# Another order of the FFN layers' instructions in the second plan of an eight-core kernel

## The chip, the cores and the metric

The kernel runs on all eight cores of one Trainium2 chip, with one program and different inputs on each core. The metric is the device time of the slowest core, in microseconds. Each of the four sequences of the batch is split over two cores: the even one runs the first plan (tiles 0 to 4 of the sequence), the odd one the second plan (tiles 5 to 7, for which it also needs parts of the tiles before them). The cores exchange nothing.

## The reference

The change touches only the last of four parts, a stack of six layers (DEPTH) of windowed attention and a gated feed-forward network. Cut to what matters:

```
for i in range(DEPTH):
    x = attn_layer(shift_tokens(x), Wqkv[i], q_scale[i], k_scale[i], Wo[i]) + x
    x = ffn_layer(shift_tokens(x), ln_g[i], ln_b[i], W1[i], b1[i], W2[i], b2[i]) + x

attn_layer: q, k, v = split(x @ Wqkv); q, k = l2norm(q)*qs, l2norm(k)*ksc; rotary on q and k
            softmax of 8*q@k within a window of 32 and the 32 tokens before it, @ v, @ Wo
ffn_layer:  layer norm of x; a, gate = split(xn @ W1 + b1); (a * gelu(gate)) @ W2 + b2
```

There are 16 heads of 64; a tile is 128 tokens of 128 channels, and q, k and v of a tile are 128x1024 each. All of it is float32.

## The kernel before

The first two parts (a global attention and its quantized linear layer, then a recurrent attention) fill a core up to about 445 us on core 5; the FFN part, `l1_ffn_phase`, runs from there to 1065 us, and a short store phase ends the program.

**Plans and steps.** A `Plan` lists steps (layer, tile, whole). The second plan has 27: five each in layers 0, 1 and 2 and four each in layers 3, 4 and 5. Step 10 (layer 2, tile 3) is not whole: only its k and v are computed. `plan.source(n)` is the step of the layer before that makes the input of step n: for five-step layers n - 5, for four-step layers n - 4.

**A software pipeline written out by hand.** Every engine runs `for n in range(-4, N + 6)` over one function, `first_part(n)` for the first plan and `second_part(n)` for the second. Each lists calls such as `project_q(n + 2, 0)`, guarded by `whole` or `real` of that step. The second argument is the half: 512 of the 1024 columns, or 8 of 16 heads. The order of the calls is the order of the instructions on the engine, as each engine works in order; across engines every call waits on semaphores for its inputs and for the buffers that it overwrites. So moving a call moves its waits with it.

**What one step does**, by engine and line:

- PE: `project` (L1703) multiplies a tile of XA by Wqkv into PR, one half at a time, for q, k and v in turn. PR's half is free when ACT and DVE have read the one before. `turn_q`, `turn_k` (L1719, into PS), `turn_o` (into PR) and `turn_p` (L1758, into PT1) are transposes. `scores` (L1740, L1745), `values` (L1774), `output` (L1785, by Wo into PM), `turn_xf` (L1790), `turn_xn` (L1796), `gate` and `linear` (L1800), `narrow` (L1818).
- DVE: `tables` (L1935, at the first step of a layer), `rotate_q` and `rotate_k` (L1945, L1946), `norm_q`, `norm_k` (L1962), `norm_x` (L1972 to L1975), `roots_floor`, `roots_shift`, `roots_guess` (the start of one inverse square root for q, k and x together), `roots_done` (a wait for POOL's `refine`), `normalize_x` (L2006), `scale_q` (L1994), `scale_k` (L1999), `maxima` (L2014, L2015), `add_up` (L2020), `invert` (L2024), `divide` (L2030), `output` (L2037, writes XB), `gated` (L2044), `add` (L2054, writes XA for the next layer).
- ACT: `square` (L1539, of q and k), `take_v`, `take_qT`, `take_kT`, `take_oT`, `take_p`, `take_xn` (copies out of PSUM, L1553 to L1588), `exps` (L1579) and `gelu` (L1595), each with a table load ahead of it, and `weights` (DMA issues for a later layer).
- POOL: `add` (L1458, the second term of the rotation), `refine` (L1473 to L1482, ten small operations, then a semaphore) and once `clear_v2` (L1492).
- SP: for each whole step ten copies of V into V2, which `values` reads.

In the second plan the first half of q and k is rotated by DVE and then squared by ACT, the second half squared and then rotated, so that only one of them reads a half of PR at a time.

**The cycle through a layer.** `project_q` of a step waits for `add` of its source step (semaphore `xa_kept`), and `refine` takes in the sums of q and k of one step and the layer norm of the step three before it. normalize_x, turn_xn, take_xn, gate, gelu, linear, gated, narrow and add are the FFN of a step, one after the other and each on another engine than the one before.

## Time and profile before

| | us |
|---|---|
| time, median of 3 (lowest to highest) | 1072.27 (1071.6 to 1092.26) |
| the profiled execution | 1072.84 |
| its span (core 5, the slowest) | 1071.0 |
| even cores (0, 2, 4, 6) | 1046.3 to 1047.9 |
| odd cores (1, 3, 5, 7) | 1067.6 to 1071.0 |

Share of the span of core 5 in which each engine is busy, over the whole program: PE 80%, DVE 79%, ACT 57%, POOL 31%; the DMA queues moved 47 GB/s on average. The page's chain of waits covers only the store phase, so for the FFN part the timeline has to be read: one line for each group of instructions, with the idle time of the engine ahead of it and what ended it. PE there is a matmul, PEld the weight load that overlaps it; ends of matmuls are modelled.

### The profile page before, as it was taken

How to read it: one execution, taken by the hardware profiler on the slowest of the kernel's cores; microseconds unless marked ns; L12 is line 12 of the kernel's file. 1: busy time of each engine (PE TensorE's matmuls, PEld its weight loads, DVE VectorE, ACT ScalarE, POOL GpSimd, SP SyncE). 2: the span in 40 equal slices, each digit the busy share in tenths (PEclk: the TensorE clock that was granted, in tenths of full speed). 3: DMA queues.
4: the chain of work that ended last, by engine and by line, in shares of the span. 5: the costliest groups of instructions: out<-in, count | busy, mean ns of one | idle time of the engine just before them, and what ended most of it. 6: DMA issues, size and time to landing. Idle time of an engine off the chain costs nothing. (4 is left out here: it accounts for less than half of the span.)

```text
span 1071.0 us, 24924 instructions; the slowest of 8 cores (1046.3 to 1071.0 us)
## 1 busy us (share of the span) xinstructions
PE 855.2 (80%) x9825; PEld 571.0 (53%) x9825; DVE 841.3 (79%) x1791; ACT 613.5 (57%) x1123; POOL 337.4 (31%) x610
## 2 busy tenths in 40 slices
PE   1768887878859888467989999789888898889874
PEld 0314655555644566235656666555565566555663
DVE  7978888889336686666889989779987988888862
ACT  1645777777826652144666666465665656666651
POOL 7068800000002321264234323424322333223410
PEclk9999999999969998688999999899999999999995
DMA  7500000000000000211211251043214311521110
GB/s 170 143 2 1 3 2 2 2 2 2 3 3 1 1 2 1 100 42 43 68 50 41 70 144 45 5 119 76 61 46 129 84 41 46 149 64 41 41 41 8
DMA packets 35253, 50.74 MB, mean 47 GB/s; under 512 B 6960, under 2 KB 19502, under 8 KB 34350
## 3 DMA queue, kind: packets, MB, share of 16 engines
q1 hardware_dynamic: 28358, 38.46, 14.7%
q10 hardware_dynamic: 6760, 10.48, 3.2%
q8 instruction: 84, 1.38, 0.5%
q14 instruction: 51, 0.42, 0.1%
HBM read 21.45 MB, written 0.20 MB: 20 GB/s over the span
## 5 line engine op out<-in xcount | busy, mean ns | idle before, releaser
L1703 PE MATMUL PR<-Wqkv,XA 128*128 128x512 f32 x320 | 181.3, 651 | 42.8 <-issue 12.8
L819 DVE TENSOR_REDUCE mxh<-pS 128x1 f32<-128x512 f32 x256 | 159.1, 682 | 21.7 <-PE pS L610 17.1
L513 ACT ACTIVATE PT<-pE 128x512 f32<-128x512 f32 x256 | 135.1, 604 | 36.1 <-PE pE L623 35.2
L1458 POOL TENSOR_TENSOR qc<-qc,t2q 128x512 f32<-128x512 f32 x52 | 65.1, 1272 | 275.6 <-DVE t2q L1946 269.5
L623 PE MATMUL pE<-qTe,kT 64*128 64x128 bf16 x1024 | 84.0, 225 | 7.5 <-ACT PT L513 7.1
L1703 PEld LDWEIGHTS PR<-Wqkv,XA 128*128 128x128 f32 x320 | 50.1, 196 | 69.9 <-issue 57.2
L1945 DVE TENSOR_TENSOR qc<-PR,t_cos_q 128x512 f32<-128x512 f32 x52 | 35.9, 691 | 46.8 <-ACT sqa L1539 31.8
L1458 POOL TENSOR_TENSOR kc<-kc,t2k 128x512 f32<-128x512 f32 x54 | 69.6, 1309 | 6.5 <-POOL rr L1482 6.4
L1579 ACT ACTIVATE E<-E 128x512 f32<-128x512 f32 x52 | 32.8, 630 | 66.4 <-DVE E L2015 66.4
L635 PE MATMUL pO<-PT,Vaug 128*9 128x128 f32 x2048 | 70.6, 282 | 0.0
L1569 ACT ACTIVATE kT<-PS 64x512 f32<-64x512 f32 x108 | 63.7, 590 | 5.3 <-PE PS L1719 2.4
L610 PE MATMUL pS<-kT,qTm 64*128 64x512 bf16 x128 | 48.8, 446 | 22.2 <-DVE mxh L819 16.8
L1774 PE MATMUL PO<-V,TP 128*32 128x128 f32 x1664 | 57.1, 278 | 11.0 <-POOL V L1492 7.2
L623 PEld LDWEIGHTS pE<-qTe,kT 64*128 64x128 bf16 x1024 | 57.9, 97 | 14.6 <-ACT PT L513 12.1
L1800 PE MATMUL PF<-xnT,W 128*128 128x128 f32 (+1 forms) x312 | 52.5, 309 | 12.6 <-ACT G L1595 8.3
L1774 PEld LDWEIGHTS PO<-V,TP 128*32 128x32 f32 x1664 | 42.9, 110 | 34.7 <-issue 26.6
L1559 ACT ACTIVATE qT<-PS 128x512 f32<-128x512 f32 x52 | 30.9, 595 | 50.5 <-PE PS L1719 50.5
L610 PE MATMUL pS<-kT,Ktok 64*128 64x512 bf16 x128 | 45.0, 420 | 16.7 <-DVE mxh L819 16.6
L409 POOL COPY XA<-XN 64x128 f32<-64x128 f32 x10 | 2.9, 286 | 174.0 <-ACT XN L502 173.7
L1785 PEld LDWEIGHTS PM<-oT,Wo 128*128 128x128 f32 x416 | 50.4, 192 | 11.9 <-issue 11.9
L1745 PE MATMUL PS<-kT,qT 128*32 128x128 f32 x1664 | 56.2, 276 | 0.0
L635 PEld LDWEIGHTS pO<-PT,Vaug 128*9 128x9 f32 x2048 | 51.1, 93 | 8.5 <-issue 1.8
(297 smaller groups left out, 2056.4 us busy)
## 6 DMA issues: line engine op xcount, KB each, us to landing
V<-V SPq DMA_DIRECT2D x156, 128.0 KB, 2.4
V<-V SPq DMA_DIRECT2D x104, 64.0 KB, 2.0
Wqkv<-in_L_ffn_Wqkv ACTq DMA_DIRECT2D x4, 1536.0 KB, 7.2
Wqkv<-in_L_ffn_Wqkv SPq DMA_DIRECT2D x2, 1536.0 KB, 9.0
Wo<-in_L_ffn_Wo ACTq DMA_DIRECT2D x4, 512.0 KB, 11.3
W<-in_L_ffn_W ACTq DMA_DIRECT2D x4, 341.0 KB
Wo<-in_L_ffn_Wo SPq DMA_DIRECT2D x2, 512.0 KB, 10.5
W<-in_L_ffn_W SPq DMA_DIRECT2D x2, 341.0 KB
```

Source lines behind the costliest of these rows:

```text
L513: act.activation(PT[:, (n * HEADS + h) % RING, 4 * part:4 * part + 4], pE[:, e % BANKS], ACT.Exp, scale=SCALE0).then_inc(s["exp_done"], 1)
L610: pe.matmul(pS[:, j % BANKS, :], twoQ[n % 2][r, h // 2, :], kT[r, h // 2, a * 512:a * 512 + 512], start=True, stop=True).then_inc(s["s_rea ...
L623: mm = pe.matmul(pE[:, e % BANKS, j % 4, :], kT[r, h // 2, j * P:j * P + P], qTe[r, h // 2, :], start=True, stop=True)
L635: mm = pe.matmul(pO[r:r + D0 + 1, q, :], Vaug[:, j, h, :], PT[:, (n * HEADS + h) % RING, j, :], start=(j == 0), stop=(j == NT - 1), skip_g ...
L819: dve.tensor_reduce(mxh[:, h, a:a + 1], pS[:, j % BANKS, :], AX_X, ALU.max).then_inc(s["max_done"], 1)
L1458: ins = pool.tensor_tensor(dst, dst, halves(t2[:])[:, :, e, :], ALU.add)
L1569: ins = act.activation(kT[r, a, 4 * h:4 * h + 4, WINDOW + P * u:WINDOW + P * u + P], chunks(PS[r, h, :]), ACT.Copy)
L1703: pe.matmul(PR[:, h, :], tile(XA, n), Wqkv[:, l % 2, c:c + 512], start=True, stop=True)\
L1745: mm = pe.matmul(PS[r:r + WINDOW, g, (c % 4) * P:(c % 4) * P + P], qT[:, c, r:r + WINDOW], kT[:, :, c, k:k + D1], start=False, stop=(c % 4 ...
L1774: mm = pe.matmul(PO[r:r + WINDOW, (c % 4) * P:(c % 4) * P + P], TP[:, c, r:r + WINDOW], V2[:, i[n] % 2, w, :, c, :], start=True, stop=True ...
L1785: mm = pe.matmul(yA, Wo[:, steps[n][0] % 2, c, :], oT[:, c, :], start=(c == 0), stop=(c == NCH - 1))
L1800: mm = pe.matmul(fwide[0:w, k, :], W1[:, steps[m][0] % 2, first + c:first + c + w], xnT[:], start=True, stop=True)
```

## The change

All four functions `second_part` (POOL, ACT, PE, DVE) get another order of calls. The calls, their waits and their operations stay the same, and `first_part` does too. The loops over n begin elsewhere in the step in the new text, so a call may stand with n + 3 where it stood with n + 2; what counts is the order in the repeating sequence.

Read as repeating sequences, from the same call on:

- PE: turn_xn before the first values instead of behind it; gate before the second turn_p; the second project_v behind it; linear before the second values; narrow right behind the first turn_o, ahead of turn_q and the second turn_o, instead of behind turn_xf and both; turn_xf behind the first project_q.
- DVE: norm_x between the halves of rotate_q instead of ahead of add; both maxima and then roots_done and normalize_x ahead of the second half of rotate_k and of add_up; gated ahead of the second divide; output behind it; scale_k last, behind add.
- ACT: take_xn ahead of the second exps and gelu ahead of the second take_p; both take_v behind that; the second take_oT behind the first take_qT.
- POOL: the sequence is the same but for clear_v2, which comes behind the first add of the next k.

```diff
--- before.py
+++ after.py
@@ -1507,13 +1507,14 @@
 
                 def second_part(n):
                     if real(n + 1):
-                        add_k(n + 1, 0)
                         add_k(n + 1, 1)
                     if whole(n + 2):
                         add_q(n + 2, 0)
                         add_q(n + 2, 1)
                     if real(n + 2) or whole(n - 1):
                         refine(sums(plan, n + 2, n - 1), n + 2 + 1)
+                    if real(n + 2):
+                        add_k(n + 2, 0)
                     if n == -1:
                         clear_v2()
 
@@ -1639,11 +1640,31 @@
                         weights(n - 2)
 
                 def second_part(n):
+                    if real(n + 1):
+                        square_k(n + 1, 0)
+                        square_k(n + 1, 1)
+                    if whole(n):
+                        exps(n, 0)
+                        take_p(n, 0)
+                    if whole(n - 2):
+                        take_xn(n - 2)
+                    if whole(n):
+                        exps(n, 1)
+                    if whole(n - 2):
+                        gelu(n - 2)
+                        weights(n - 2)
+                    if whole(n):
+                        take_p(n, 1)
+                    if real(n + 1):
+                        take_v(n + 1, 0)
+                        take_v(n + 1, 1)
                     if whole(n):
                         take_oT(n, 0)
+                    if whole(n + 1):
+                        take_qT(n + 1, 0)
+                    if whole(n):
                         take_oT(n, 1)
                     if whole(n + 1):
-                        take_qT(n + 1, 0)
                         take_qT(n + 1, 1)
                     if whole(n + 2):
                         square_q(n + 2, 0)
@@ -1651,24 +1672,6 @@
                     if real(n + 1):
                         take_kT(n + 1, 0)
                         take_kT(n + 1, 1)
-                    if real(n + 2):
-                        square_k(n + 2, 0)
-                        square_k(n + 2, 1)
-                    if whole(n + 1):
-                        exps(n + 1, 0)
-                        take_p(n + 1, 0)
-                        exps(n + 1, 1)
-                    if real(n + 2):
-                        take_v(n + 2, 0)
-                    if whole(n - 1):
-                        take_xn(n - 1)
-                    if whole(n + 1):
-                        take_p(n + 1, 1)
-                    if whole(n - 1):
-                        gelu(n - 1)
-                        weights(n - 1)
-                    if real(n + 2):
-                        take_v(n + 2, 1)
 
                 for n in range(-4, N + 6):
                     (second_part if plan.first else first_part)(n)
@@ -1865,20 +1868,6 @@
                         project_k(n + 2, 1)
 
                 def second_part(n):
-                    if whole(n):
-                        turn_o(n, 1)
-                    if whole(n - 2):
-                        narrow(n - 2)
-                    if whole(n + 2):
-                        project_q(n + 2, 0)
-                    if whole(n + 1):
-                        turn_q(n + 1, 1)
-                    if whole(n + 2):
-                        project_q(n + 2, 1)
-                    if real(n + 1):
-                        turn_k(n + 1, 0)
-                    if real(n + 2):
-                        project_k(n + 2, 0)
                     if real(n + 1):
                         turn_k(n + 1, 1)
                     if real(n + 2):
@@ -1892,25 +1881,39 @@
                         output(n)
                     if whole(n + 1):
                         turn_p(n + 1, 0)
-                    if real(n + 2):
-                        project_v(n + 2, 1)
+                    if whole(n - 1):
+                        turn_xn(n - 1)
                     if whole(n + 1):
                         values(n + 1, 0)
                     if whole(n - 1):
-                        turn_xn(n - 1)
+                        gate(n - 1)
                     if whole(n + 1):
                         turn_p(n + 1, 1)
+                    if real(n + 2):
+                        project_v(n + 2, 1)
                     if whole(n - 1):
-                        gate(n - 1)
+                        linear(n - 1)
                     if whole(n + 1):
                         values(n + 1, 1)
                         turn_o(n + 1, 0)
                     if whole(n - 1):
-                        linear(n - 1)
+                        narrow(n - 1)
                     if whole(n + 2):
                         turn_q(n + 2, 0)
+                    if whole(n + 1):
+                        turn_o(n + 1, 1)
+                    if whole(n + 3):
+                        project_q(n + 3, 0)
                     if whole(n):
                         turn_xf(n)
+                    if whole(n + 2):
+                        turn_q(n + 2, 1)
+                    if whole(n + 3):
+                        project_q(n + 3, 1)
+                    if real(n + 2):
+                        turn_k(n + 2, 0)
+                    if real(n + 3):
+                        project_k(n + 3, 0)
 
                 for n in range(-4, N + 6):
                     (second_part if plan.first else first_part)(n)
@@ -2102,51 +2105,50 @@
                         divide(n + 1, 0)
 
                 def second_part(n):
+                    if real(n + 1) and (n + 1 == 0 or steps[n + 1][0] > steps[n + 1 - 1][0]):
+                        tables(n + 1)
+                    if whole(n + 1):
+                        rotate_q(n + 1, 0)
+                    if whole(n - 2):
+                        norm_x(n - 2)
+                    if whole(n + 1):
+                        rotate_q(n + 1, 1)
+                    if real(n + 1):
+                        rotate_k(n + 1, 0)
+                    if whole(n + 1):
+                        norm_q(n + 1)
+                    if real(n + 1):
+                        norm_k(n + 1)
+                    if real(n + 1) or whole(n - 2):
+                        roots_floor(sums(plan, n + 1, n - 2))
+                        roots_shift(sums(plan, n + 1, n - 2))
+                        roots_guess(sums(plan, n + 1, n - 2))
                     if whole(n):
-                        add_up(n, 0)
+                        maxima(n, 0)
+                        maxima(n, 1)
                     if real(n + 1) or whole(n - 2):
                         roots_done(n + 1 + 1)
                     if whole(n - 2):
                         normalize_x(n - 2)
+                    if real(n + 1):
+                        rotate_k(n + 1, 1)
                     if whole(n):
+                        add_up(n, 0)
                         add_up(n, 1)
                         invert(n)
                         divide(n, 0)
                     if whole(n + 1):
                         scale_q(n + 1)
+                    if whole(n - 2):
+                        gated(n - 2)
+                    if whole(n):
+                        divide(n, 1)
                     if whole(n - 1):
                         output(n - 1)
-                    if whole(n):
-                        divide(n, 1)
+                    if whole(n - 2):
+                        add(n - 2)
                     if real(n + 1):
                         scale_k(n + 1)
-                    if whole(n - 2):
-                        gated(n - 2)
-                    if whole(n - 1):
-                        norm_x(n - 1)
-                    if whole(n - 2):
-                        add(n - 2)
-                    if real(n + 2) and (n + 2 == 0 or steps[n + 2][0] > steps[n + 2 - 1][0]):
-                        tables(n + 2)
-                    if whole(n + 2):
-                        rotate_q(n + 2, 0)
-                        rotate_q(n + 2, 1)
-                    if real(n + 2):
-                        rotate_k(n + 2, 0)
-                    if whole(n + 2):
-                        norm_q(n + 2)
-                    if real(n + 2):
-                        norm_k(n + 2)
-                    if real(n + 2) or whole(n - 1):
-                        roots_floor(sums(plan, n + 2, n - 1))
-                        roots_shift(sums(plan, n + 2, n - 1))
-                        roots_guess(sums(plan, n + 2, n - 1))
-                    if whole(n + 1):
-                        maxima(n + 1, 0)
-                    if real(n + 2):
-                        rotate_k(n + 2, 1)
-                    if whole(n + 1):
-                        maxima(n + 1, 1)
 
                 for n in range(-4, N + 6):
                     (second_part if plan.first else first_part)(n)
```

## Rows read from the trace of the kernel before

**Rows 1.** Cores: span and mean granted clock.

```profile
core 4: 1047.9 us, clock 0.952
core 5: 1071.0 us, clock 0.945
```

**Rows 2.** Windows: us, busy (count) of PE, PEld, DVE, ACT, POOL; PEclk, DMA share, GB/s.

```profile
557.00:560.00 3.00, 3.00 (x7) 1.42 (x6) 2.62 (x5) 1.55 (x3) 1.52 (x2) 0.50 0.02 5
708.00:711.00 3.00, 1.53 (x7) 0.72 (x6) 2.96 (x5) 0.94 (x2) 2.26 (x9) 1.00 0.00 0
...
761.00:1004.00 243.00, 213.76 (x2313) 144.48 (x2312) 210.93 (x407) 152.95 (x264) 82.90 (x154) 1.00 0.27 71
```

**Rows 3.** Timeline of core 5, one step: start us, length us, engine, operation, [idle before].

```profile
871.78 0.69 DVE L1945 TENSOR_TENSOR qc<-PR,t_cos_q 128x512 f32<-128x512 f32 x1 [1.29 <-PE PR L1703]
...
874.29 0.69 DVE L1945 TENSOR_TENSOR qc<-PR,t_cos_q 128x512 f32<-128x512 f32 x1 [1.22 <-ACT sqa L1539]
...
882.06 0.60 PE L1758 MATMUL PT<-ident,E 128*128 128x128 f32 x4
...
882.53 1.10 PE L1703 MATMUL PR<-Wqkv,XA 128*128 128x512 f32 x2
...
882.97 0.26 POOL L1482 TENSOR_TENSOR rr<-tp,rr 128x33 f32<-128x33 f32 x1
...
884.22 0.62 DVE L2006 TENSOR_SCALAR xn<-xm,rr 128x128 f32<-128x128 f32 x1
...
885.83 0.93 PE L1800 MATMUL PF<-xnT,W 128*128 128x128 f32 x6
...
886.69 1.08 PE L1774 MATMUL PO<-V,TP 128*32 128x128 f32 x32
...
887.68 0.87 ACT L1595 ACTIVATE G<-PF,ffn_cols 128x128 f32<-128x128 f32 x3
...
887.70 0.66 PE L1719 MATMUL PR<-ident,on 128*128 128x128 f32 x4
...
888.61 0.93 PE L1800 MATMUL PF<-xnT,W 128*128 128x128 f32 x6 [0.25 <-ACT G L1595]
...
890.76 0.93 PE L1818 MATMUL PF<-H,W 128*128 128x128 f32 x6 [0.24 <-DVE H L2044]
...
891.74 0.72 DVE L2054 SCALAR_TENSOR_TENSOR XA<-PF,ffn_cols,XB 64x128 f32<-64x128 f32 x2 [0.16 <-PE PF L1818]
...
892.51 1.13 PE L1703 MATMUL PR<-Wqkv,XA 128*128 128x512 f32 x2 [0.81 <-DVE XA L2054]
...
893.74 0.69 DVE L1945 TENSOR_TENSOR qc<-PR,t_cos_q 128x512 f32<-128x512 f32 x1 [1.29 <-PE PR L1703]
```

**Rows 4.** Timeline, starts of rotate_q around a five-step-layer step and a layer's first.

```profile
618.26 0.69 DVE L1945 TENSOR_TENSOR qc<-PR,t_cos_q 128x512 f32<-128x512 f32 x1 [0.21 <-PE PR L1703]
...
639.13 0.69 DVE L1945 TENSOR_TENSOR qc<-PR,t_cos_q 128x512 f32<-128x512 f32 x1 [0.21 <-PE PR L1703]
...
827.41 0.69 DVE L1945 TENSOR_TENSOR qc<-PR,t_cos_q 128x512 f32<-128x512 f32 x1 [1.29 <-PE PR L1703]
...
849.84 0.69 DVE L1945 TENSOR_TENSOR qc<-PR,t_cos_q 128x512 f32<-128x512 f32 x1
```

**Rows 5.** Timeline, normalize_x behind its wait, add_k and scale_q of step 11.

```profile
689.76 0.29 DVE L2006 TENSOR_SCALAR xn<-xm,rr 128x128 f32<-128x128 f32 x1 [2.24 <-POOLq L1483]
689.92 3.45 POOL L1458 TENSOR_TENSOR kc<-kc,t2k 128x512 f32<-128x512 f32 x2 [0.25 <-POOL rr L1482]
689.96 2.30 DVE L1994 TENSOR_TENSOR qc<-qc,rr 128x1024 f32<-128x1024 f32 x1
```

**Rows 6.** Timeline, PE after a wait of 2.10 and one of 1.47.

```profile
556.71 1.86 PE L1703 MATMUL PR<-Wqkv,XA 128*128 128x512 f32 x2 [2.10 <-ACT sqa L1539]
...
709.99 0.66 PE L1758 MATMUL PT<-ident,E 128*128 128x128 f32 x4 [1.47 <-ACT E L1579]
```

**Rows 7.** Timeline, clear_v2.

```profile
477.69 7.37 POOL L1492 MEMSET V<- 64x2048 f32 x4 [0.25 <-POOL rr L1482]
```

## The prediction

> **What bounds the kernel now.** I read the spans of the cores first. The even cores (first plan, five output tiles) run code that the change leaves alone and end near 1047.9 us; the odd ones (second plan) set the time with up to 1071.0 us [rows 1]. Around this span the profiled run needs 1.8 us (1072.84 less 1071.0), and its time is 0.6 us over the median of 1072.27. Whatever the change does for odd cores, the kernel cannot come much below 1047.9 + 1.8 = 1049.7 us, 2.1% under the median.
>
> The windows by stage come next: in 761 to 1004 us PE is busy for 213.8 of 243 us and DVE for 210.9, at full granted clock [rows 2]. Neither is full, so I read one step in the timeline. The reader should see a pattern that repeats every 21.96 us: the first multiply of rotate_q starts at 871.78 and at 893.74 [rows 3]. Twenty-six whole steps have it. Call that start T.
>
> The cycle of waits that closes in this period: rotate_q at T; POOL's last operation of refine starts at T + 11.19 and ends at T + 11.45; normalize_x, which DVE reaches only after rotate_k, maxima and add_up, at T + 12.44 (884.22); turn_xn, take_xn, gate, gelu, linear, gated, narrow, and add at 891.74, 7.52 after normalize_x; then 2.00 us from add through project_q to the next rotate_q (7.52 + 12.44 + 2.00 = 21.96). project_q waits for add since from layer 3 on a layer has four steps, so the source of step n + 3 is step n - 1. DVE has two gaps in it, 1.29 us before rotate_q and 1.22 us before its second half, which waits for ACT's squares [rows 3].
>
> In layers of five steps project_q does not wait for add, and the same order takes 20.87 us (618.26 to 639.13) [rows 4]. So two kinds of step have to be costed apart.
>
> **The change part by part.** No instruction is added or dropped. I place the new order on the old rows, from T.
>
> *DVE, start of the step.* norm_x moves into the gap between the halves of rotate_q. It takes 0.95 us of 1.22 and hides there: ACT's squares end that gap. scale_k moves behind add, into the other gap: 1.22 us while PE does project_q, hidden as well. Everything up to the guess of the roots keeps its place, so refine still ends at T + 11.45.
>
> *The wait for the roots.* roots_done and normalize_x go ahead of the second half of rotate_k and of add_up. DVE is through with maxima at T + 10.65 and stands 0.9 us. A wait for POOLq is released some 0.09 us after refine ends, so normalize_x starts at S = T + 11.54 and not at T + 12.44: -0.90. POOL's add_k needs the second half of rotate_k, which now is behind normalize_x, so POOL is quiet then. With POOL adding, normalize_x takes 0.62 us; the one right behind a wait for POOL took 0.29 [rows 3, 5]: -0.33. Bounds for this term: 0 and -0.33; I take the whole, since the row has the same neighbours.
>
> *The FFN chain on ACT.* After xn come turn_xn, take_xn, one more ACT operation of 128x512, gelu's table load and gelu (3.46 us from normalize_x to gelu before, 884.22 to 887.68 [rows 3]). The one more was take_p and is exps; I allow +0.05 for it. gate comes behind values on PE, at S + 1.65 and is done at S + 2.58; gelu starts at S + 3.18, so that is covered by 0.6 us.
>
> *From linear to add.* linear starts at S + 4.11. turn_p and project_v, which now stand between gate and linear, need 0.86 + 0.47 + 1.03 us from S + 1.65, that is until S + 4.01: covered, by 0.1 us only. Before, narrow came 2.15 us after linear (888.61 to 890.76). Now values and turn_o stand between: 0.86 + 1.01 + about 0.50 by the spacing of gate, values, turn_o and of turn_p, project_v [rows 3] = 2.37: +0.22. add follows narrow by 0.98 as before, then 2.00 to rotate_q: narrow, turn_q, turn_o take 0.78 + 0.44 + 0.50 until project_q, as long as narrow, add and the release. Sum for a step of a four-step layer: -0.90 - 0.33 + 0.05 + 0.22 = -0.96, so 21.00 us.
>
> *Five-step layers.* There project_q used to go right behind narrow. Now it stands behind turn_q and turn_o, at S + 8.20; plus 1.23 the next T comes at S + 9.43: 20.97 instead of 20.87, +0.10.
>
> *scale_q against POOL.* add_k now runs from S + 1.6 to S + 4.1, and scale_q would start at S + 3.6. The one scale_q that met add_k in the trace took 2.30 us for 1.22, and add_k 3.45 for 2.51 [rows 5]. If that holds, scale_q ends 0.5 us later, at S + 5.3; gated waits until S + 5.1 for linear anyway, and ends at S + 6.1, before PE is ready for narrow (S + 6.48). Covered by 0.3 us; without this cover it costs up to 0.5 a step. The Trainium skill, in "SBUF — State Buffer", section "Who interferes with whom", says a VectorE instruction with two SBUF inputs and a GpSimd one that reads SBUF exclude each other for a whole instruction, the later one fully blocked; the two stretched rows agree, and by it the sum stays as it is, as scale_q waits for at most the rest of one add (0.5 us).
>
> *First tile of a layer.* tables (four operations, 1.7 us) precede rotate_q. Before they partly hid in the 1.29 us gap: 827.41 to 849.84 is 22.43, only 0.47 over a usual step [rows 4]. Now scale_k fills it, so the step takes 22.5: no gain there (+0.07), twice. In layer 1 they already cost 1.55, and made PE stand 2.10 us; its clock then fell to half and the next step took 1.1 us more [rows 2, 6]. Now PE stands 1.75 us by the same working. A wait of 1.47 left the clock full [rows 2, 6]; I take the fall as gone, -1.0 (bounds -1.0 and +1.1 at each of four layers).
>
> *Start.* rotate_k of step 0 now waits for the roots: +1.2 us. clear_v2 (7.37 us, and values of step 0 wait for it) moves behind add_k, which waits for rotate_k behind maxima and roots: 477.7 + 1.2 + 1.3 + 1.3, in all +3.6; project_v no longer fills this wait: +0.3 [rows 7]. Sum +3.9 (+2.5 to +4.5).
>
> *Steps without FFN, and the step of layer 2 that has only k and v.* No FFN chain pays there; scale_q behind add_k costs 0.3 in each of three. In the k-only step norm_x has no rotate_q to hide behind: +1.0; the wait for the roots and turn_q ahead of project_q, with PE at half clock, another 0.7; two more steps 0.2. With the two later steps without FFN among them +2.4, with the one at the start (0.3) +2.7.
>
> *Drain.* turn_k waits for scale_k behind add: +0.7; the last narrow stands ahead of turn_xf and so delays the last norm_x: +0.8, less 0.3: +1.2. The last two steps are otherwise one chain, as before.
>
> **The sum.** +3.9 + 2.7 + 0.5 (five steps of +0.1) - 1.0 - 8.6 (nine steps of -0.96) + 0.15 + 1.2 = -1.1 us. The span becomes 1069.9, the profiled run 1071.7, the median 1071.2.
>
> **Rivals.**
> 1. *The clock falls at the first tile of each layer.* 1.75 us of waiting lies between 1.47 (full) and 2.10 (half). Four falls at 1.1 us in place of the one that there was: +5.4 against my sum's terms of -1.0 and 0, so 1075.6.
> 2. *The clock falls in every step (slower).* PE used to do project_v between turn_p and turn_xn; now it stands there for 1.1 us (T + 10.9 to T + 12.0). If this makes its clock drop, turn_xn, values and gate run at half speed right on the chain: a projection took 1.86 instead of 1.10 us after the fall [rows 3, 6], so +1.6 to 2 us a step, +40 for 22 steps: 1111 us. It decides once a 1.1 us wait is enough in a busy stretch. The wait of 1.47 us speaks against it [rows 2, 6].
> 3. *The thin covers do not hold.* linear has 0.1 us, gated 0.3, and normalize_x may keep 0.62 us. Each lets 0.3 to 0.5 slip per step; one in 20 steps is +8: 1079.
> 4. *The DVE gaps are truly won (faster).* If roots came before DVE needs them, DVE's own work, 21.96 less its two gaps = 19.45 us, would be the period: -29 us over the steps, and the even cores would then set 1049.8. Refine's end at T + 11.45 against maxima's at T + 10.65 speaks against it.
> 5. *The order changes nothing.* Possible only if all is hidden; the cycle above contains moved instructions, so no.
>
> **Chances.** Forecast with its small misses (1065 to 1075) 0.6; rival 1 0.13; rival 3 0.17; rival 2 and other ways of losing over 21 us 0.07; rival 4 and the like 0.03. 2% is about what a measurement of this kernel can tell from no change. Faster 0.03, within 2% 0.9, slower 0.07. Of the unknown terms the start gives 2, the falls 5, a step's covers 8; range 1062 to 1082.
>
> **What would show it.** Right: starts of rotate_q 21.0 us apart in late layers and near 21.0 in layer 1; normalize_x 0.3 us long, each behind a wait of some 0.9 us for POOLq; 22.5 at first tiles; the first values some 3.6 us later; drain 1 us longer. Wrong: linear waiting for project_v, narrow for gated, half clock inside a step, or another period in five-step layers. It would be wrong as a whole if one more wait of 1 us closed in each step, as 22 steps multiply it.

## The result and the profile after

| | before | after |
|---|---|---|
| median of 16 runs each, us | 1072.18 | 1069.79 |
| ratio, 95% interval | | 0.9976 [0.9969, 0.9984] |
| slowest core of the profiled run, us | 1071.0 (core 5) | 1066.8 (core 3) |
| even cores, us | up to 1047.9 | 1045.6 to 1047.8 |

The new order makes the kernel 2.4 us faster, 0.24%. The interval leaves 1.0 out, so the gain is real, and it is well within the 2% that the prediction took as no change. The spans of the cores of the kernel after, against [rows 1]:

```profile
core 3: 1066.8 us, clock 0.945
core 4: 1045.6 us, clock 0.954
core 5: 1065.1 us, clock 0.943
...
core 7: 1066.5 us, clock 0.945
```

Each engine has nearly the work that it had; the page of the kernel after (engine, busy us, share, instructions):

```profile
PE 841.2 (79%) x9825; PEld 567.3 (53%) x9825; DVE 847.0 (79%) x1791; ACT 611.7 (57%) x1123; POOL 337.0 (32%) x610
```

So the change is one of waits (and of one short overlap, below). The timeline of core 3 shows one step of the kernel after (columns as in [rows 3]):

```profile
978.50 0.69 DVE L1948 TENSOR_TENSOR qc<-PR,t_cos_q 128x512 f32<-128x512 f32 x1
...
981.01 0.69 DVE L1948 TENSOR_TENSOR qc<-PR,t_cos_q 128x512 f32<-128x512 f32 x1 [0.35 <-ACT sqa L1540]
...
989.69 0.26 POOL L1482 TENSOR_TENSOR rr<-tp,rr 128x33 f32<-128x33 f32 x1
...
990.03 0.28 DVE L2009 TENSOR_SCALAR xn<-xm,rr 128x128 f32<-128x128 f32 x1 [0.79 <-POOLq L1483]
...
991.65 2.51 POOL L1458 TENSOR_TENSOR kc<-kc,t2k 128x512 f32<-128x512 f32 x2 [1.71 <-DVE t2k L1949]
...
993.09 0.88 ACT L1596 ACTIVATE G<-PF,ffn_cols 128x128 f32<-128x128 f32 x3
...
993.63 1.61 DVE L1997 TENSOR_TENSOR qc<-qc,rr 128x1024 f32<-128x1024 f32 x1
...
994.02 0.93 PE L1803 MATMUL PF<-xnT,W 128*128 128x128 f32 x6
...
996.38 0.83 PE L1821 MATMUL PF<-H,W 128*128 128x128 f32 x6
...
997.26 0.71 DVE L2057 SCALAR_TENSOR_TENSOR XA<-PF,ffn_cols,XB 64x128 f32<-64x128 f32 x2
...
998.03 1.12 PE L1706 MATMUL PR<-Wqkv,XA 128*128 128x512 f32 x2
...
999.26 0.69 DVE L1948 TENSOR_TENSOR qc<-PR,t_cos_q 128x512 f32<-128x512 f32 x1
```

A step is 999.26 - 978.50 = 20.76 us, where it was 21.96 [rows 3]. Three things are to be seen. The gaps of 1.29 and 1.22 us before the halves of rotate_q are gone, but for 0.35. A new wait stands before normalize_x: 0.79 us for POOLq, the roots. And normalize_x takes 0.28 instead of 0.62, since POOL's add_k now comes after it. One cost is new: scale_q takes 1.61 us where it took 1.22, as it now runs into add_k. On core 5 each of the 26 normalize_x took 0.28 to 0.29 us, and 25 of them waited for POOLq, 26.1 us in all.

The starts of rotate_q give the whole FFN part by terms. Core 5 of both kernels, intervals in us. Here and below only whole steps are counted, from 0; the k-only step has no number, so from there on a number is one less than in the plan (the layers' first tiles are whole steps 5, 14, 18 and 22):

| from step to step | before | after | difference | predicted |
|---|---|---|---|---|
| 0 to 2 (start) | 43.31 | 47.14 | +3.83 | +3.9 |
| 2 to 3 (without FFN) | 18.66 | 18.84 | +0.18 | +0.3 |
| 3 to 4, 6 to 9 (five-step layers) | 83.47 | 82.98 | -0.49 | +0.4 |
| 5 to 6, behind layer 1's first tile | 21.99 | 22.04 | +0.05 | -0.9 |
| 4 to 5, 17 to 18, 21 to 22 (first tiles) | 67.28 | 67.10 | -0.18 | +0.15 |
| 9 to 14 (k-only step and layer 3's first tile) | 122.41 | 123.43 | +1.02 | +2.4 |
| 14 to 17, 18 to 21, 22 to 25 (nine steps) | 197.59 | 188.93 | -8.66 | -8.6 |
| 25 to the end (drain) | 67.02 | 67.55 | +0.53 | +1.2 |

The differences add to -3.72 us, against -1.1 in the prediction and -2.4 in the medians. (The span of core 5 fell by more, 5.9 us, since its first rotate_q already came 2.2 us earlier. On cores 1, 3 and 7 it came 1.6 us earlier, 0.4 later and 0.8 earlier, so this part varies from core to core and is not counted to the new order.)

The nine steps of layers 3 to 5 hide two things in one number (-8.66). Seven of them took 20.73 to 20.75 us, 1.21 less than before. The two behind the first tiles, steps 14 and 18, took 21.75 and 21.99. PE's timeline on core 7 (steps 18 and 22) shows why, as [rows 6] did for before:

```profile
853.21 1.98 PE L1706 MATMUL PR<-Wqkv,XA 128*128 128x512 f32 x2 [2.03 <-ACT sqa L1540]
...
939.03 1.10 PE L1706 MATMUL PR<-Wqkv,XA 128*128 128x512 f32 x2 [2.03 <-ACT sqa L1540]
```

The wait of 2.03 us at a first tile is the same, but the projection behind it took 1.98 us once and 1.10 once. The granted clock on core 5, at the same two tiles (windows, columns as in [rows 2]):

```profile
851.60:854.20 2.60, 2.56 (x6) 1.45 (x7) 1.77 (x4) 1.33 (x3) 0.79 (x1) 0.52 0.18 50
937.40:940.00 2.60, 2.27 (x8) 1.20 (x9) 2.25 (x5) 2.31 (x5) 0.74 (x1) 1.00 0.25 78
```

0.52 is the lower level of 1.2 GHz for nearly the whole window, 1.00 the full 2.4 GHz. With a fall the step took 0.9 to 1.3 us more on the odd cores.

At the start, the memsets of clear_v2 stand where they were predicted, and values of step 0 waits for them (timeline of core 3, POOL and PE, against [rows 7]):

```profile
480.92 7.37 POOL L1492 MEMSET V<- 64x2048 f32 x4
...
488.34 1.93 PE L1777 MATMUL PO<-V,TP 128*32 128x128 f32 x32 [10.84 <-POOL V L1492]
```

### The profile page after: what moved, and what is told of

It reads as the page before. It is cut to its first block and busy times, and to the rows that moved or that the text cites. A ratio compares the mean times of both kernels' runs of the same rounds, so it can differ in the third digit from the quotient of the medians.

```text
span 1066.8 us, 24922 instructions; the slowest of 8 cores (1045.6 to 1066.8 us)
## 1 busy us (share of the span) xinstructions
PE 841.2 (79%) x9825; PEld 567.3 (53%) x9825; DVE 847.0 (79%) x1791; ACT 611.7 (57%) x1123; POOL 337.0 (32%) x610
## 5 line engine op out<-in xcount | busy, mean ns | idle before, releaser
L1803 PEld LDWEIGHTS PF<-xnT,W 128*128 128x128 f32 (+1 forms) x312 | 39.7, 190 | 31.8 <-ACT G L1596 24.5
L1748 PEld LDWEIGHTS PS<-kT,qT 128*32 128x32 f32 x1664 | 42.2, 109 | 22.4 <-issue 22.4
```

What stands on the lines that cost most here:

```text
L1748: mm = pe.matmul(PS[r:r + WINDOW, g, (c % 4) * P:(c % 4) * P + P], qT[:, c, r:r + WINDOW], kT[:, :, c, k:k + D1], start=False, stop=(c % 4 ...
L1803: mm = pe.matmul(fwide[0:w, k, :], W1[:, steps[m][0] % 2, first + c:first + c + w], xnT[:], start=True, stop=True)
```

## The experiments

Theory at the outset: the position of normalize_x against the roots and of norm_x in the gap give the gain, a cycle through POOL's roots, normalize_x, the FFN and the next rotate_q sets the step, and the start and the first tiles take most of the gain back. Rivals: DVE's own work sets the step; the clock or the meeting of DVE and POOL sets it; the start is hidden. Ratios are to the kernel before, on the chip of that run.

**The wait for the roots, put back behind the second half of rotate_k.** From the kernel after:

```diff
+                    if real(n + 1):
+                        rotate_k(n + 1, 1)
                     if real(n + 1) or whole(n - 2):
                         roots_done(n + 1 + 1)
                     if whole(n - 2):
                         normalize_x(n - 2)
-                    if real(n + 1):
-                        rotate_k(n + 1, 1)
```

> The changed kernel, but on DVE the second half of rotate_k stands ahead of roots_done and normalize_x again. In the changed kernel DVE waits 0.79 us for POOL at this place, and this half of rotate_k takes 1.20 us, so it fills the wait and normalize_x starts about 0.4 us later. Theory (the cycle rotate_q, refine, normalize_x, gelu, linear, gated, narrow, add, rotate_q sets the period): a step takes 20.75 + 0.4 = 21.15 us, and 22 such steps make the kernel some 8 us slower than the changed one, about 1078 us, though DVE stands less. Rival (DVE's own work and its waits set the period): the 0.79 us wait is filled, a step takes 20.0 us, and the kernel gets some 17 us faster, 1053 us.

Measured: median 1073.41 us, ratio 1.0026 [0.9999, 1.0053]; the step is 21.06 us (+0.31), and normalize_x starts at T + 11.85 instead of T + 11.53. Timeline of core 3:

```profile
949.93 0.28 DVE L2009 TENSOR_SCALAR xn<-xm,rr 128x128 f32<-128x128 f32 x1
...
951.70 0.69 DVE L2023 TENSOR_REDUCE den<-E 128x8 f32<-128x512 f32 x1 [0.90 <-ACT E L1580]
...
954.87 0.86 DVE L2047 SCALAR_TENSOR_TENSOR H<-PF,ffn_cols,G 128x128 f32<-128x128 f32 x3 [0.34 <-PE PF L1803]
```

The step is 0.31 us longer, not 0.4, and the time 1073.41 instead of 1078. DVE has the same work and now waits 0.90 us for ACT's exps and 0.34 us for linear further on. A delay of normalize_x by 0.32 came out in full in the step: the chain behind normalize_x is on the cycle, and the rival (20.0 us a step) falls.

**norm_x and turn_xf back to where they were.** On PE turn_xf stands ahead of the second turn_o again; on DVE:

```diff
                         rotate_q(n + 1, 0)
-                    if whole(n - 2):
-                        norm_x(n - 2)
...
                         output(n - 1)
+                    if whole(n - 1):
+                        norm_x(n - 1)
                     if whole(n - 2):
                         add(n - 2)
```

> The changed kernel, but norm_x stands ahead of add again and turn_xf ahead of the second turn_o and project_q. Theory (norm_x hides in the wait for ACT's squares between the halves of rotate_q only where it stands now): the wait there goes back to about 1.2 us from 0.35, add comes 0.95 to 1.3 us later on the cycle, and a step takes 21.7 to 22.05 us; the kernel is 21 to 28 us slower than the changed one, 1090 to 1097 us. Rival (norm_x costs nothing in either place, the gain came from the order of the FFN chain alone): 20.75 us a step, 1070 us.

Measured: 1108.49 us, ratio 1.0337 [1.0304, 1.0371], the step 22.17 us (+1.42). Timeline of core 3:

```profile
946.99 0.69 DVE L1948 TENSOR_TENSOR qc<-PR,t_cos_q 128x512 f32<-128x512 f32 x1 [1.22 <-ACT sqa L1540]
...
963.76 0.30 DVE L1975 BATCH_NORM_STATS2 st<-PM 128x6 f32<-128x128 f32 x1 [0.58 <-PE PM L1793]
```

The gap of 1.22 us is back, and norm_x, now in the part that has no slack, waits another 0.58 us for turn_xf. The step lost more than the forecast 0.95 to 1.3 us; the second wait, which the forecast did not have, is the likely reason. Of the moves undone here this one costs most.

**A shorter refine, in both kernels.** The first four of its ten operations are left out on the odd cores (there plan.first is not zero), so the roots are coarser.

```diff
-                    ch.do(pool.tensor_tensor(w, y, y, ALU.mult))
-                    ch.do(pool.tensor_tensor(w, w, x, ALU.mult))
-                    ch.do(pool.tensor_scalar(w, w, -FIT_CUBE, FIT, ALU.mult, ALU.add))
-                    ch.do(pool.tensor_tensor(y, w, y, ALU.mult))
+                    if not plan.first:
+                        ...
```

On the kernel after:

> The changed kernel with the first four of the ten operations of refine left out on the odd cores, so that their inverse square roots are only roughly right: POOL is done 1.3 us sooner. Theory (the wait for POOL lies on the cycle): the 0.79 us wait of DVE is gone and normalize_x starts 0.79 us sooner; linear can follow by at most 0.5 us, since values and project_v ahead of it on PE then bind; a step takes 20.0 to 20.3 us, the kernel is 10 to 16 us faster, held at 1050 us by the even cores. Rival (the wait for POOL is slack, another wait takes its place): 20.75 us a step and 1070 us.

Measured: 1049.69 us, ratio 0.9789 [0.9758, 0.9819], the step 19.87 us (-0.88), more than the 0.45 to 0.75 forecast. The only wait that DVE has left in such a step is the 0.35 us for ACT's squares, so here its own row of work sets the period. The odd cores end at 1034.5 to 1041.8 us, so the even ones set the time. On core 3 (timeline) the roots are there 0.5 us before DVE asks:

```profile
960.11 0.25 POOL L1483 TENSOR_TENSOR rr<-tp,rr 128x33 f32<-128x33 f32 x1
...
960.89 0.28 DVE L2010 TENSOR_SCALAR xn<-xm,rr 128x128 f32<-128x128 f32 x1
```

On the kernel before:

> The kernel before with the first four of the ten operations of refine left out on the odd cores, so that their inverse square roots are only roughly right: POOL is done 1.3 us sooner. Theory (in the order before, DVE comes to normalize_x 0.9 us after POOL is done, so the wait for POOL is not on the cycle there; it is the change that puts it on): steps stay at 20.87 and 21.96 us, apart from add_k, which now starts 1.3 us earlier and may meet normalize_x no longer (up to 0.3 us less a step); the kernel takes 1064 to 1072 us. Rival (POOL's roots are on the cycle in either order): 0.88 us less a step, as in the changed kernel with the short refine, 1052 us.

Measured: 1070.67 us, ratio 0.9984 [0.9972, 0.9997], and the late steps grew to 22.23 us (+0.28). Timeline of core 7:

```profile
986.22 2.50 POOL L1458 TENSOR_TENSOR kc<-kc,t2k 128x512 f32<-128x512 f32 x2 [0.62 <-DVE t2k L1947]
...
987.91 0.89 DVE L2007 TENSOR_SCALAR xn<-xm,rr 128x128 f32<-128x128 f32 x1
```

Earlier roots brought nothing to the steps there: DVE came to normalize_x late anyway, and add_k, started earlier, stretched it from 0.62 to 0.89 us. That 0.27 is the whole growth of the step. That the kernel still came out no slower has other places: on core 7 the start (steps 0 to 2) took 40.05 us instead of 43.36, and the step behind layer 1's first tile, without a fall of the clock, 21.16 instead of 21.93. The pair shows what the new order did: it put POOL's roots on the cycle, where an edit of POOL's 1.2 us now pays 0.88 a step.

**The kernel before, with add_k held back until normalize_x is done.** This gives the short normalize_x without a new order.

```diff
                         refine(sums(plan, n + 2, n - 1), n + 2 + 1)
+                    if whole(n - 1):
+                        pool.wait_ge(s["xn_ready"], i[n - 1] + 1)
```

> The kernel before, with one wait more: POOL starts add_k of a step only when normalize_x is done. Nothing waits for add_k within 2 us there, and nothing else is changed. Theory (part of the gain is that normalize_x no longer meets POOL): normalize_x takes 0.29 instead of 0.61 us, a step takes 21.6 instead of 21.96 us in layers of four steps and 20.6 instead of 20.87 in those of five, and the kernel is 5 to 7 us faster than before, 1066 us. Rival (the length of normalize_x comes of something else, or it is not on the cycle): no change, 1072 us, or slower by the later add_k.

Measured: 1091.41 us, ratio 1.0175 [1.0139, 1.0211]. The theory missed; the rival had named a loss, without its size. normalize_x took 0.28 us as forecast, but the meeting moved to scale_q. Timeline of core 3:

```profile
965.20 2.50 POOL L1458 TENSOR_TENSOR kc<-kc,t2k 128x512 f32<-128x512 f32 x2 [1.36 <-DVE xn L2008]
...
966.65 2.14 DVE L1996 TENSOR_TENSOR qc<-qc,rr 128x1024 f32<-128x1024 f32 x1
...
971.98 0.94 PE L1820 MATMUL PF<-H,W 128*128 128x128 f32 x6 [1.18 <-DVE H L2046]
...
973.72 2.07 PE L1705 MATMUL PR<-Wqkv,XA 128*128 128x512 f32 x2 [0.81 <-DVE XA L2056]
...
975.90 0.69 DVE L1947 TENSOR_TENSOR qc<-PR,t_cos_q 128x512 f32<-128x512 f32 x1 [2.24 <-PE PR L1705]
```

scale_q takes 2.14 us for 1.22, gated comes late, narrow waits 1.18 us and project_q another 0.81 (0.81 as in [rows 3]). In this step the clock is at its lower level behind the two waits (window 973.7 to 976 of the same core):

```profile
973.70:976.00 2.30, 2.28 (x4) 1.14 (x5) 0.10 (x1) 0.00 (x0) 0.00 (x0) 0.50 0.68 157
```

project_q takes 2.07 us for 1.1 here, but not in every late step. On this core the same window around the start of rotate_q showed a clock of 0.50 to 0.77 in 8 of the 12 steps from 14 on and 1.00 in the other 4; the late steps took 22.54 to 23.49 us instead of 21.96. This is rival 2 of the prediction, in another kernel and in part: half clock inside many ordinary steps is possible with short waits. The same two waits (1.17 and 0.81) stand in front of windows at 1.00 too, so they make a fall possible and not certain; that it takes the two together is not shown.

**add_k held back until scale_q is done, in the kernel after.**

```diff
+                    if n >= 0 and whole(n + 2):
+                        pool.wait_ge(s["q_scaled"], i[n + 2] + 1)
                     if real(n + 2):
                         add_k(n + 2, 0)
```

> The changed kernel, but from step 2 on POOL starts add_k of a step only when scale_q of that step is done. In the changed kernel scale_q meets add_k and takes 1.61 us instead of 1.22. Theory (two cycles are equally long: DVE's work with its two waits, and the FFN chain over ACT and PE): scale_q takes 1.22 us, yet add still has to wait for narrow, and a step stays at 20.6 to 20.75 us; 1067 to 1070 us. Rival (DVE's work with its waits alone sets the period): a step takes 20.36 us, 8 us faster than the changed kernel, 1062 us.

Measured: 1067.79 us, ratio 0.9962 [0.9941, 0.9983], the step unchanged at 20.75 us. Timeline of core 7:

```profile
991.37 1.22 DVE L1999 TENSOR_TENSOR qc<-qc,rr 128x1024 f32<-128x1024 f32 x1
...
993.76 0.69 DVE L2035 TENSOR_TENSOR on<-PO,rden 128x512 f32<-128x512 f32 x1 [0.18 <-PE PO L1779]
```

scale_q is back at 1.22 us, and the 0.39 us go into DVE's standing for PE further on (the trace marks 0.18 of it). So in the kernel after two paths from normalize_x to rotate_q have one length: the FFN chain, and DVE's own instructions, which stand without a gap that the trace marks from 990.03 to 999.26. The forecast cover of the collision held, with nothing over.

**tables in the wait for the roots.** The tables get two buffers; those of a layer's first tile are made a step ahead, those of q and of k at different steps. From the kernel after:

```diff
-        tab = {k: sb("t_" + k, [P, OWN, D1]) for k in rot}
+        tab = {k: sb("t_" + k, [P, 2, OWN, D1]) for k in rot}
...
-                    if real(n + 1) and (n + 1 == 0 or steps[n + 1][0] > steps[n + 1 - 1][0]):
+                    if n + 1 == 0:
                         tables(n + 1)
...
+                    if opens(n + 3):
+                        tables(n + 3, (("q", 0),))
+                    if opens(n + 2):
+                        tables(n + 2, (("k", D1),))
                     if real(n + 1) or whole(n - 2):
                         roots_done(n + 1 + 1)
```

> The changed kernel with two sets of rotation tables. The four operations of tables no longer stand ahead of rotate_q at a layer's first tile: two of them are done a step earlier and two in the step before, each time in the 0.79 us in which DVE waits for POOL. Theory (at a first tile the tables lie on the cycle, 1.6 us each at five layers, and the longer stand of PE drops its clock at some of them, about 1 us each time at two or three): first-tile steps take 20.8 instead of 22.37 us, the step after one 20.75 instead of up to 22.06, no PE wait near 1.8 us is left; about 8 + 3 = 11 us faster than the changed kernel, 1059 us. Rival (PE's clock falls in these steps for another reason, such as the layer's new weights): the steps after a first tile keep their 21.6 to 22.06 us, about 8 us faster, 1062 us.

Measured: 1063.48 us, ratio 0.9913 [0.9892, 0.9935], a gain, but 4 us short of the forecast. The first-tile step takes 21.04 us instead of 22.36, the one before it 20.98 to 21.2 instead of 20.75, and the one behind it 20.74 to 20.77: no fall of the clock there. The rest of 0.3 us in each is a wait for DVE's own last table (timeline of core 7):

```profile
922.34 0.29 DVE L2009 TENSOR_SCALAR xn<-xm,rr 128x128 f32<-128x128 f32 x1 [0.26 <-DVE t_sin_k L1938]
```

Another part of the shortfall is a fall at a new place. Step 11, in layer 2, took 22.01 us on core 7 where it took 20.74 in the kernel after, while the one before it took 20.86 instead of 21.50: 0.6 us more for the two. PE waits there twice, and then its clock falls:

```profile
712.12 0.66 PE L1761 MATMUL PT<-ident,E 128*128 128x128 f32 x4 [1.47 <-ACT E L1580]
...
713.94 0.30 PE L1799 MATMUL PF<-ident,xn 128*128 128x128 f32 x1 [1.17 <-DVE xn L2009]
...
716.00:718.00 2.00, 2.00 (x10) 2.00 (x11) 1.93 (x4) 1.08 (x3) 1.62 (x2) 0.53 0.00 0
```

In the kernel after the same two waits of 1.47 and 1.17 us stand in this step on core 7, and the clock stays at 1.00 in it.

**clear_v2 ahead of everything.** The even cores keep their order; on the odd ones the memsets precede POOL's loop.

```diff
-                    if n == -1:
-                        clear_v2()
+                if plan.first:
+                    clear_v2()
                 for n in range(-4, N + 6):
```

> The changed kernel with the four memsets of clear_v2 ahead of POOL's first add on the odd cores, where POOL stands 5.9 us, instead of behind the first add of step 1. They take 7.37 us, so this first add comes some 1.4 us late. Theory (values of step 0 wait 10.8 us for the memsets and everything in the first steps is late by it): the start of rotate_q of step 2 comes about 38 us after that of step 0 instead of 47.2; some 9 us faster than the changed kernel, 1061 us. Rival (the copies of V into V2 or the first roots hold values of step 0 as long): 1068 to 1070 us.

Measured: 1066.25 us, ratio 0.9939 [0.9916, 0.9962]; steps 0 to 2 took 43.3 us on core 7, 5 more than forecast. Timeline of core 7:

```profile
454.78 7.37 POOL L1493 MEMSET V<- 64x2048 f32 x4 [5.93 <-issue]
...
458.50 1.82 DVE L130 TENSOR_SCALAR rr<-ss 128x32 int32<-128x32 int32 x1
...
460.36 1.82 DVE L134 TENSOR_SCALAR rr<-rr 128x32 int32<-128x32 int32 x1
```

POOL's idle stretch ahead of its first add was no free time: it stood 5.93 us with no releaser in the profile before the first memset. It is then done at 462.15, and the first add comes behind it. Two small DVE operations took 1.82 instead of 0.18 us beside the memsets.

**clear_v2 in two halves,** each behind the second add_k of its step, and values of step 0 waits for the first half alone.

```diff
+                    if n in (-1, 0):
+                        clear_v2((n + 1,))
...
-                    if n == -1:
-                        clear_v2()
...
                     if n == 0:
+                        pe.wait_ge(s["zeroed"], 6 if plan.first else 8)
+                    if n == 1 and plan.first:
                         pe.wait_ge(s["zeroed"], 8)
```

> The changed kernel with clear_v2 of the odd cores in two halves: the two memsets of the buffer that step 0 uses right behind add_k of step 0, where POOL stands 5.4 us, the other two behind add_k of step 1; values of step 0 wait for the first two only. Theory (the place of the memsets holds the first steps by the 10.8 us that values waits for them): the start of rotate_q of step 2 comes 37 to 38 us after that of step 0 instead of 47.2; 9 us faster than the changed kernel, 1061 us. Rival (behind the memsets another wait ends nearly as late, such as the copies into V2): 44 us or more from step 0 to step 2, 1067 us.

Measured: 1058.76 us, ratio 0.9874 [0.9847, 0.99]; steps 0 to 2 take 37.06 us on core 5, so 10 us came back where 47.14 had been spent. The start came as forecast, and the time 2 us better. The start was worth more than the whole gain of the change. The same kernel, run again for its clock:

> The same kernel as a_clear_split once more, one look, for the steps after a layer's first tile: theory (a wait of PE of about 1.8 us stands at the edge of what makes its clock fall): some of these steps take 20.75 us and others 21.6 to 22.1 us, not the same ones as in the first look. Rival (the clock falls at fixed places): the same steps are the long ones on every core.

Measured: 1059.04 us. The step behind a first tile, in us, on cores 1, 3, 5 and 7 (20.75 is without a fall):

```
first tile   after                    halves                   halves, again
step 5       22.04 22.06 22.04 22.04  20.74 20.75 22.04 22.04  22.05 20.74 22.04 22.05
step 14      21.70 21.89 21.75 21.73  21.89 21.64 21.78 21.83  21.72 21.27 21.76 21.80
step 18      21.91 20.76 21.99 21.98  20.74 21.79 22.05 20.74  21.95 21.26 22.03 20.75
step 22      20.75 21.62 20.74 20.73  21.50 22.04 20.73 21.41  20.74 21.25 20.73 21.38
```

Two executions of one kernel differ on the same core and step, so the place alone doesn't decide (the rival of fixed places falls), though most places came out alike in both. Behind step 14 the clock fell all 12 times, behind the others 9, 8 and 6 times. What decides in a given case stays open.

**Both repairs together,** clear_v2 in halves and tables in the wait, with no other edit:

> Both edits together: clear_v2 in two halves and two sets of tables filled in the wait for POOL. Theory (the two gains are at different places and add up): 7 us (tables) + 9 us (memsets) less than the changed kernel on the odd cores, which come to about 1050 us and so near the even cores' 1048 us; 1052 to 1054 us. Rival (the even cores or a shared limit hold the time earlier): 1056 us or more.

Measured: 1050.57 us, ratio 0.9808 [0.979, 0.9827]. This beats both kernels and the forecast by 1.4 us; the odd cores now end beside the even ones (cores):

```profile
core 3: 1047.9 us, clock 0.955
core 4: 1047.1 us, clock 0.952
core 5: 1050.2 us, clock 0.952
core 6: 1049.2 us, clock 0.950
```

**Filling the wait for the roots too,** with the first half of add_up; ACT does exps one place earlier for it.

```diff
                         maxima(n, 1)
+                    if whole(n):
+                        add_up(n, 0)
...
                     if whole(n):
-                        add_up(n, 0)
                         add_up(n, 1)
```

> As a_split_tables, and DVE's first add_up is moved into its 0.79 us wait for POOL, ACT's second exps ahead of take_xn. Theory (two cycles of equal length, DVE's and the FFN chain over ACT and PE): shortening DVE's by 0.6 us and the table load's start by up to 0.6 us still leaves PE with values, turn_o, narrow, turn_q, turn_o between linear and project_q, so a step takes 20.6 to 20.75 us. Rival (only DVE's cycle counts): 20.15 us a step and 12 us less on the odd cores; then the even cores set 1050 us.

Measured: 1057.54 us, ratio 0.9874 [0.9855, 0.9893], 7 us slower than without the fill. Usual steps came down only to 20.64 us, as scale_q moved under POOL's add and took 2.20 us; the step ahead of a first tile's rose to 22.75 on core 7 (on core 3 mostly the next one did, to 22.77). The forecast had the usual step right and nothing of this. Timeline of core 7 there:

```profile
809.03 0.30 PE L1800 MATMUL PF<-ident,xn 128*128 128x128 f32 x1 [1.77 <-DVE xn L2010]
...
811.61 2.20 DVE L1998 TENSOR_TENSOR qc<-qc,rr 128x1024 f32<-128x1024 f32 x1
...
812.25 1.92 PE L1705 MATMUL PR<-Wqkv,XA 128*128 128x512 f32 x2
```

add_up and the q tables together no longer fit the wait. PE stands 1.77 us for xn, and the projection behind takes 1.92 instead of 1.02 us (windows of the same core):

```profile
806.00:809.00 3.00, 1.26 (x12) 1.02 (x10) 2.93 (x7) 1.57 (x3) 1.40 (x6) 1.00 0.00 0
809.00:812.00 3.00, 2.97 (x42) 2.68 (x43) 2.93 (x6) 2.10 (x4) 1.77 (x2) 0.78 0.00 0
812.00:815.00 3.00, 3.00 (x19) 1.81 (x21) 1.92 (x2) 2.19 (x6) 0.72 (x1) 0.65 0.73 238
```

## Why the prediction was right, and where its steps missed

The time was right (1071.2 forecast, 1069.79 measured, range 1062 to 1082), and so was the reason that the gain is small: steps win what the start and the edges lose. How near it came is in part luck, as several terms missed and some of the misses cancel. Step by step:

- **The wait for the roots (-0.90) and the short normalize_x (-0.33)** held: normalize_x at T + 11.53 against T + 11.54 forecast, and 0.28 us long. Delaying it moved the step one to one; shortening refine moved it by 0.88.
- **From normalize_x to the next rotate_q** the forecast was 9.46 us, the trace has 9.23. gelu starts 3.06 us behind normalize_x, not 3.18, and add 0.88 behind narrow, not 0.98. The mis-sized terms are exps for take_p (+0.05 was allowed; gelu came 0.12 us ahead of the forecast, so it saved about 0.07) and the unchanged 0.98. From linear to narrow 2.36 us came against 2.37. So the step is 20.75 and not 21.00.
- **Five-step layers** were forecast 0.10 us slower, on project_q behind turn_q and turn_o; they became 0.13 faster. This has the wrong sign. rotate_q does not wait there for project_q but stands in DVE's own row of instructions, 9.23 us from normalize_x, the same as in the other layers, and shorter than the 9.43 that the prediction put on PE. project_q starts 7.90 us behind normalize_x, not 8.20, and is done 0.31 us before rotate_q starts (core 5, the step from 598.92). So the sign missed by about the same 0.23 us by which the FFN chain came out shorter.
- **scale_q against add_k** was forecast to end 0.5 us later and be covered; it took 1.61 instead of 1.22 and was just covered. Cover and cost are equal: taking the meeting away changed nothing. The Trainium skill, in "SBUF — State Buffer", section "Who interferes with whom", says that a VectorE instruction with two SBUF inputs contends with a GpSimd one that reads SBUF, and that the ports that they share are an exclusive lock. The traces agree. In the kernel after, add_k had 0.53 us to run when scale_q began, and scale_q grew by 0.39; with add_k held behind normalize_x it had 1.05 to run and scale_q grew by 0.92; with the fill 1.11 and 0.98. Growth is the rest less 0.13 or 0.14 each time. In [rows 5], where both began within 0.04 us, both grew, and it is the same pattern: add_k is two instructions (x2) of 1.25 us. scale_q grew by 1.08 on the rest of the first, 1.21 us, and the second add took 2.24 us, as scale_q then ran.
- **The clock at the first tile of layer 1** was forecast to stay full, -1.0. This failed: the wait came out at 2.25 us there and at 2.03 us in later layers, not at 1.75, and the clock fell on all four odd cores, as it had on three of four before. Later layers, forecast without a fall, had it in 8 of 12 cases. That is rival 1 in part. On core 5 two such falls cost 2.24 us over the nine late steps, and these steps, at 20.75 and not 21.00, would have won 9 x 0.25 = 2.25 more than forecast; so their sum came out as forecast with two misses in it.
- **The start**: +3.8 against +3.9. **The k-only step** and its neighbours: +1.0 against +2.4; the bounds had no row of before for a wait of this kind, and the size was taken too high. **The drain**: +0.5 against +1.2.
- **Rival 3** (thin covers): linear did not wait for project_v, and no cover slipped. **Rival 4**: DVE's own work sets the period only once roots come early, at 19.87 us, not the 19.45 worked out. Of the 0.42 us more, 0.39 is scale_q, which still takes 1.61 us there; the 0.35 us of wait for ACT's squares that stay are made good by the shorter normalize_x. Then the even cores set the time, as said.

## What to carry to other kernels

Moving an instruction into a gap that another engine ends is a gain only until the next cycle closes, so lay the new order out from one start to the next on every engine, and look which two cycles become equal. Price what happens once (clearing, tables, the first tile) beside what happens each step: here +3.8 us at the start outweighed three of the seven faster steps, while splitting one clear and placing the tables in a wait took the ratio from 0.9976 to 0.9808, a further gain seven times that of the new order. A wait is not free room for any work: what fits must be short enough, and must not push a two-input VectorE operation under GpSimd's adds.

## What the runs showed of the hardware

- GpSimd's add stretched VectorE's multiply by almost exactly the rest of the add (1.22 to 1.61, 2.14 and 2.20 us with 0.53, 1.05 and 1.11 us to run), while the add, already running, kept its 2.5 us. Moving one collision away made the next: normalize_x short, scale_q long.
- A memset on GpSimd, which reads nothing, stretched VectorE's 128x32 tensor_scalar from 0.18 to 1.82 us: from 458.50 to 460.32, about where the third of the four memsets ends (four in 7.37 us from 454.78).
- After a wait of 2.03 us TensorE's clock fell in some executions of the same instruction and not in others. Behind shorter ones it did so too: behind waits of 1.18 and 0.81 us close together it was at 0.50 to 0.77 around rotate_q in 8 of 12 late steps and at 1.00 in the other 4, and behind 1.47 and 1.17 us it fell to 0.53 in the kernel with the tables moved and stayed at 1.00 in the kernel after. It fell behind 1.77 us in the fill, while a wait of 1.35 at the tables left it full (the step behind took 20.75 us). So no single length of wait divides the two here.
- GpSimd stood 5.93 us before its first instruction behind the change of parts, with no releaser in the profile. Memsets put there began only behind that time, so it could not be used in this way. What GpSimd waits for there is open.
